# K and Q of a DiT block rotated on GpSimd instead of VectorE, with a new split of the evictions and of the absolute sums

## What was changed

- ScalarE copies all 128 rows of a K or Q result from PSUM to one of two fp32 buffers in SBUF, and this alone frees the bank. ScalarE waits for the rotation two places back before it fills a buffer again.
- GpSimd does the rotation from that buffer: three multiplications, one copy of the upper half and one addition, 512 columns each. Its loads of weights are put between the rotations by a table of units.
- TensorE waits at the start of a head for the GpSimd count `p_kq` instead of the banks.
- VectorE copies both halves of the transposed tile and takes every second absolute sum, between its maximum and its wait for the exponentials.
- The bank counts (`FREED`) and the waits that count absolute sums follow from this. `modt` is bf16 to make room.

```diff
@@ -76,7 +76,7 @@
 INDEX = {it: n for n, it in enumerate(ITEMS)}
 FREED = []
 for n, it in enumerate(ITEMS):
-    FREED.append((FREED[n - 2] if n >= 2 else 0) + (2 if it[0] in "KQ" else 1))
+    FREED.append(n // 2 + 1)
 DONE = {it: n + 1 for it, n in INDEX.items()}
 ROPE_ORDER = [n for n, it in enumerate(ITEMS) if it[0] in "KQ"]
 ROPED = {ITEMS[n]: m for m, n in enumerate(ROPE_ORDER)}
@@ -89,9 +89,19 @@
 PIECE = {pc: n for n, pc in enumerate(PIECES)}
 
 
+def piece_item(n):
+    kind, i = PIECES[n]
+    return {"k": ("K", i, 3), "q": ("Q", i, 1), "m": ("M", i // 2, 0)}[kind]
+
+
 def piece_done(n):
-    kind, i = PIECES[n]
-    return DONE[{"k": ("K", i, 3), "q": ("Q", i, 1), "m": ("M", i // 2, 0)}[kind]]
+    return DONE[piece_item(n)]
+
+
+UNIT_OF = {it: u for u in range(NU) for it in unit_items(u) if it}
+PIECES_AT = {u: [n for n in range(5, len(PIECES))
+                 if UNIT_OF.get(piece_item(n - 5), -1) + 1 == u] for u in range(NU)}
+NABS = 128
 
 
 def build(nc):
...
@@ -301,7 +311,7 @@
         for u in range(NU):
             for n in (2 * u + 4, 2 * u + 5):
                 if n < 256:
-                    e.wait_ge(a_abs, n - 3)
+                    e.wait_ge((a_abs, v_abs)[n % 2], (n - 4) // 2 + 1)
                     load_abs(n)
             p = (u - 4) // 2
             if u >= 4 and u % 2 == 0 and p < 60:
...
@@ -430,24 +441,47 @@
             e.dma_start(out=wob[c][:, :],
                         in_=wo_d[c].rearrange("p k n -> p (k n)")).then_inc(wo_ld[c], 16)
 
+        def rotate(kind, h, t):
+            n = INDEX[(kind, h, t)]
+            m = ROPED[(kind, h, t)]
+            src = raw[m % 2]
+            cs = slice(t * 512, (t + 1) * 512)
+            dst = part(ksb, h % 2, T) if kind == "K" else part(qsb, h % 2, OWN)
+            e.wait_ge(g_free[n % 2], FREED[n])
+            if m:
+                e.wait_ge(p_kq, m)
+            e.tensor_tensor(out=rt2[0:32, :], in0=src[32:64, :], in1=sinT[32:64, cs],
+                            op=ALU.mult).then_inc(p_rot)
+            e.tensor_tensor(out=rt2[32:64, :], in0=src[0:32, :], in1=sinT[0:32, cs],
+                            op=ALU.mult).then_inc(p_rot)
+            e.wait_ge(p_rot, 3 * m + 2)
+            e.tensor_tensor(out=src[0:64, :], in0=src[0:64, :], in1=cosT[:, cs],
+                            op=ALU.mult).then_inc(p_rot)
+            e.tensor_copy(out=dst[64:128, cs], in_=src[64:128, :])
+            e.wait_ge(p_rot, 3 * m + 3)
+            e.tensor_tensor(out=dst[0:64, cs], in0=src[0:64, :], in1=rt2[:, :],
+                            op=ALU.add).then_inc(p_kq)
+
         load_wv(0)
-        load_piece(0)
-        load_piece(1)
-        n = 2
-        for h in range(NH):
-            if h < 15:
+        for n in range(5):
+            load_piece(n)
+        for tg in range(4):
+            rotate("K", 0, tg)
+            if tg < 2:
+                rotate("Q", 0, tg)
+        for u in range(NU):
+            h = u // 8
+            if u % 32 == 0 and h < 12:
+                load_wv(h // 4 + 1)
+            for n in PIECES_AT[u]:
                 load_piece(n)
-                load_piece(n + 1)
-                n += 2
-            if h % 4 == 0 and h < 12:
-                load_wv(h // 4 + 1)
-            if h == 13:
+            if u == 104:
                 e.wait_ge(pe_g, DONE[("AV", 47, 0)])
                 load_wo(0)
                 load_wo(1)
-            for j in range(4):
-                load_piece(n)
-                n += 1
+            for it in unit_items(u):
+                if it and it[0] in "KQ":
+                    rotate(*it)
         e.wait_ge(pe_g, LAST_PROJ)
         load_wo(2)
         load_wo(3)
@@ -559,26 +593,6 @@
             e.tensor_scalar(out=xh[t % 6], in0=xt, scalar1=mv[:, 3:4], scalar2=tk[:, 0:1],
                             op0=ALU.mult, op1=ALU.add).then_inc(v_xh)
 
-        def rotate(kind, h, t):
-            n = INDEX[(kind, h, t)]
-            m = ROPED[(kind, h, t)]
-            ps = G[n % 2]
-            cs = slice(t * 512, (t + 1) * 512)
-            dst = part(ksb, h % 2, T) if kind == "K" else part(qsb, h % 2, OWN)
-            e.wait_ge(pe_g, n + 1)
-            if m:
-                b = ROPE_ORDER[m - 1]
-                e.wait_ge(g_free[b % 2], FREED[b])
-            e.tensor_tensor(out=rt1[:, :], in0=ps[0:64, :], in1=cosT[:, cs],
-                            op=ALU.mult).then_inc(v_rot)
-            e.tensor_tensor(out=rt2[0:32, :], in0=ps[32:64, :], in1=sinT[32:64, cs],
-                            op=ALU.mult).then_inc(v_rot)
-            e.tensor_tensor(out=rt2[32:64, :], in0=ps[0:32, :], in1=sinT[0:32, cs],
-                            op=ALU.mult).then_inc(v_rot)
-            e.wait_ge(v_rot, 3 * m + 3)
-            e.tensor_tensor(out=dst[0:64, cs], in0=rt1[:, :], in1=rt2[:, :],
-                            op=ALU.add).then_inc(g_free[n % 2])
-
         for t in range(4):
             ln_stats(t)
         e.wait_ge(pe_mod, 8)
...
@@ -633,15 +644,19 @@
                                         scalar1=1.0 if v == 1 else 0.0).then_inc(v_row)
 
         def unit_evict(it):
-            if it and it[0] in "KQ":
-                rotate(*it)
-            elif it and it[0] == "M":
+            if it and it[0] == "M":
                 add_row(it[1])
 
         def copy_t(u):
-            e.wait_ge(pe_t, 2 * u + 1)
-            e.tensor_copy(out=ptr4[:, 0:8, u % 4 * 128:(u % 4 + 1) * 128],
-                          in_=TB[0].rearrange("p (k s) -> p k s", k=8)).then_inc(v_tc)
+            for hf in range(2):
+                e.wait_ge(pe_t, 2 * u + hf + 1)
+                e.tensor_copy(out=ptr4[:, 8 * hf:8 * hf + 8, u % 4 * 128:(u % 4 + 1) * 128],
+                              in_=TB[hf].rearrange("p (k s) -> p k s", k=8)).then_inc(v_tc)
+
+        def abs_sum(n):
+            e.wait_ge(abs_ld[n % 4], 16 * (n // 4 + 1))
+            e.tensor_reduce(out=accw[:, n:n + 1], in_=part(absr, n % 4, 1024), axis=AX.X,
+                            op=ALU.add, apply_absolute_value=True).then_inc(v_abs)
 
         for u in range(NU):
             e.wait_ge(pe_s, u + 1)
@@ -652,6 +667,7 @@
                                 scalar1=SCALE_S).then_inc(v_bias)
             if u:
                 unit_evict(unit_items(u - 1)[1])
+            abs_sum(2 * u + 1)
             e.wait_ge(a_exp, u + 1)
             e.reciprocal(out=lsum[:, 4 + u % 4:5 + u % 4],
                          in_=lsum[:, u % 4:u % 4 + 1]).then_inc(v_rec)
...
@@ -923,9 +940,10 @@
             ps = G[n % 2]
             e.wait_ge(pe_g, n + 1)
             if it[0] in "KQ":
-                kind, h, t = it
-                dst = part(ksb, h % 2, T) if kind == "K" else part(qsb, h % 2, OWN)
-                e.activation(out=dst[64:128, t * 512:(t + 1) * 512], in_=ps[64:128, :],
+                m = ROPED[it]
+                if m >= 2:
+                    e.wait_ge(p_kq, m - 1)
+                e.activation(out=raw[m % 2][:, :], in_=ps[:, :],
                              func=AF.Identity).then_inc(g_free[n % 2])
             elif it[0] == "V":
                 _, g, t = it
@@ -962,12 +980,6 @@
             e.wait_ge(ld, cnt)
             e.activation(out=buf, in_=buf, func=AF.Abs, accum_out=accw[:, n:n + 1]).then_inc(a_abs)
 
-        def copy_t(u):
-            e.wait_ge(pe_t, 2 * u + 2)
-            e.activation(out=ptr4[:, 8:16, u % 4 * 128:(u % 4 + 1) * 128],
-                         in_=TB[1].rearrange("p (k s) -> p k s", k=8),
-                         func=AF.Identity).then_inc(a_tc)
-
         for u in range(NU):
             if u:
                 evict(unit_items(u - 1)[1])
@@ -978,11 +990,8 @@
                          bias=nm[:, 4 + u % 4:5 + u % 4], scale=SCALE_S,
                          accum_out=lsum[:, u % 4:u % 4 + 1]).then_inc(a_exp)
             evict(unit_items(u)[0])
-            if u:
-                copy_t(u - 1)
-            for n in (2 * u, 2 * u + 1):
-                abs_sum(n, part(absr, n % 4, 1024), abs_ld[n % 4], 16 * (n // 4 + 1))
-        copy_t(NU - 1)
+            n = 2 * u
+            abs_sum(n, part(absr, n % 4, 1024), abs_ld[n % 4], 16 * (n // 4 + 1))
         evict(("AV", 63, 0))
 
         def norm2(tt):
@@ -1124,8 +1133,7 @@
             if p % 16 == 0:
                 for b, cnt in enumerate(freed_for([("V", h // 4, t) for t in range(16)])):
                     e.wait_ge(g_free[b], cnt)
-            e.wait_ge(v_tc, 2 * p + 2)
-            e.wait_ge(a_tc, 2 * p + 2)
+            e.wait_ge(v_tc, 4 * p + 4)
             for kk in range(NKC):
                 i = e.matmul(G[n % 2][:, 0:256],
                              vs[:, kk * 512 + (h % 4) * 128:kk * 512 + (h % 4 + 1) * 128],
@@ -1159,9 +1167,7 @@
         def scores(u):
             h, i = u // 8, u % 8
             if i == 0:
-                for b, cnt in enumerate(freed_for([("K", h, t) for t in range(4)]
-                                                  + [("Q", h, t) for t in range(2)])):
-                    e.wait_ge(g_free[b], cnt)
```

(23 more changed lines are left out.)

## What the kernel has to compute

```python
q, k, v = (proj(wq), proj(wk), proj(wv))
q1r = q1 * cos + rotate_half(q1) * sin      # first 64 dimensions; the others pass unchanged
att = softmax(einsum('bhqd,bhkd->bhqk', q, k) / sqrt(HD))
y = att @ v
x = x + ga * (y @ wo.T)

def weight_quant(w):
    scale = 1.0 / clip(mean(abs(w)), EPS, None)     # over the whole of w
    return clip(round(w * scale), -1, 1) / scale
h = silu(bitlinear(x, w1)) * bitlinear(x, w2)
x = x + gb * bitlinear(h, w3)
```

## Where the time went without the edit

| what | value |
|---|---|
| timed, two runs | 3099.79 and 3370.12 us (median 3234.95) |
| profiled execution: its own time, its span | 3076.33 us, 3074.8 us |
| first to last scores matmul (128 units) | 280.2 to 1419.9 us |
| 280 to 1140 us (860 us): PE, DVE, ACT, POOL busy | 720.9, 592.3, 575.6, 41.1 us; granted clock 0.97; DMA 0.70 busy |
| 1140 to 1432 us (292 us): PE, DVE, ACT, POOL busy | 169.0, 174.1, 173.3, 11.4 us; granted clock 0.83; DMA 0.78 busy |
| longest DMA pieces of the chain of waits after 1140 us, all into absr | 38.12, 12.36, 15.38, 29.84, 14.71 us |
| L648 maximum (DVE), L977 exponentials (ACT), x128 each | 2285 and 1967 ns |
| L659 scaling (DVE) of pex, SBUF to SBUF, 470 to 1400 us | 753 ns |
| L963 absolute sum (ACT) | 1055 ns and 199 ns for the read of the accumulator |
| L928 eviction of the upper half of K or Q (ACT) | 592 ns |
| TensorE idle released by the last operation of a rotation (L579), 470 to 1400 us, all rows | 103.1 us |
| L768 (DVE, SBUF to SBUF, feed-forward part) min, median, max | 678, 693, 2849 ns |

### Profiler output for the unedited kernel

The page is one execution under the profiler, slowest core; times in us unless marked ns, Lnnn a source line. Parts: engine busy times, 40 slices in busy tenths (PEclk is TensorE's granted clock), DMA queues, the critical chain, the costliest instruction groups (busy, mean ns, idle before and its releaser), DMA issues.

```text
span 3074.8 us, 40596 instructions; the slowest of 8 cores (3053.9 to 3074.8 us)
## 1 busy us (share of the span) xinstructions
PE 2484.8 (81%) x13740; PEld 1252.4 (41%) x14000; DVE 1989.6 (65%) x2502; ACT 1595.5 (52%) x2019; POOL 294.6 (10%) x189
## 2 busy tenths in 40 slices
PE   0177888888888886746676999999999995789998
PEld 0143444444444443423332444444444442334444
DVE  2576667766666665754775777777777766963343
ACT  0123666666766665754335666666666652224332
POOL 0000000000000000000121122221222220000000
PEclk9989999999999998887887999999999996999999
DMA  9935666866696568786214767667666654345663
GB/s 183 198 120 111 167 160 168 195 169 171 162 216 166 158 168 171 195 188 198 95 72 167 234 226 235 228 227 233 224 234 227 232 178 150 105 158 176 205 195 120
DMA packets 152459, 552.23 MB, mean 180 GB/s; under 512 B 16944, under 2 KB 24752, under 8 KB 145600
## 3 DMA queue, kind: packets, MB, share of 16 engines
q1 hardware_dynamic: 136128, 465.73, 46.0%
q0 software_dynamic: 16128, 83.89, 16.8%
HBM read 612.71 MB, written 20.74 MB: 206 GB/s over the span
## 4 chain that ended last, share of the span: by engine, by line
PE 58%; DVE 22%; DMA 7%; issue 7%; ACT 2%; another core or an unknown queue 1%; SPq 1%; DVEq 1%; POOL 0%; ACTq 0%; POOLq 0%
PE PA L1251 14%; PE PC L1251 7%; PE PB L1251 7%; PE PC L1108 6%; PE PC L1115 6%; PE PA L1288 4%; DVE nm L648 4%; DMA absr<-w 4%; DVE qt L835 2%; PE PC L1130 2%; PE PC L1288 2%; PE PB L1288 2%; PE PA L1168 2%; PE PA L1227 2%; PE PB L1178 2%
## 5 line engine op out<-in xcount | busy, mean ns | idle before, releaser
L768 DVE TENSOR_SCALAR tern<-wld 128x1024 bf16<-128x1024 f32 x384 | 373.0, 994 | 412.1 <-ACT wld L1041 306.3
L1041 ACT ACTIVATE wld<-wld,cst,rws 128x1024 f32<-128x1024 f32 x384 | 461.0, 1231 | 343.4 <-DMA wld<-w 342.0
L1251 PE MATMUL PA<-q,tern 128*128 128x512 bf16 x2007 | 446.0, 380 | 7.1 <-DVE tern L772 5.0
L977 ACT ACTIVATE pex<-PA,nm 128x2048 bf16<-128x2048 f32 x128 | 251.8, 1967 | 292.3 <-DVE nm L651 272.3
L1115 PE MATMUL PC<-h_sb,wrg 128*128 128x512 bf16 x1486 | 354.4, 389 | 32.4 <-DVE ksb L579 27.6
L648 DVE TENSOR_REDUCE nm<-PA 128x1 f32<-128x2048 f32 x128 | 292.4, 2285 | 110.7 <-PE PA L1168 110.7
L1251 PEld LDWEIGHTS PA<-q,tern 128*128 128x128 bf16 x2048 | 200.9, 98 | 247.1 <-issue 6.9
L963 ACT ACTIVATE absr<-absr 128x1024 f32<-128x1024 f32 x256 | 268.0, 1055 | 56.3 <-DMA absr<-w 56.0
L1288 PE MATMUL PA<-tern,hff 128*128 128x512 bf16 x1004 | 240.9, 392 | 39.8 <-DVE hff L838 37.7
L467 POOL TENSOR_TENSOR sqacc<-sqacc,ubuf 128x1024 f32<-128x1024 f32 x64 | 195.7, 3058 | 720.0 <-ACT ubuf L1050 720.0
L1108 PE MATMUL PC<-wvb,h_sb 128*128 128x512 bf16 x983 | 227.1, 379 | 25.8 <-DVE qsb L579 16.8
(11 more groups left out here) (188 smaller groups left out, 3162.9 us busy)
## 6 DMA issues: line engine op xcount, KB each, us to landing
wld<-w SPq DMA_DIRECT2D x512, 512.0 KB, 5.1
absr<-w SPq DMA_DIRECT2D x256, 512.0 KB, 5.3
wrg<-wmr POOLq DMA_DIRECT2D x64, 512.0 KB, 11.3
mring<-wmc POOLq DMA_DIRECT2D x8, 2048.0 KB, 50.4
xrg<-x SPq DMA_DIRECT2D x16, 1024.0 KB, 8.4
wvb<-wv POOLq DMA_DIRECT2D x4, 2048.0 KB, 19.0
wrg<-wk POOLq DMA_DIRECT2D x16, 512.0 KB, 6.3
wrg<-wq POOLq DMA_DIRECT2D x16, 512.0 KB, 9.8
```

The source lines that it names most:

```text
L768: e.tensor_scalar(out=part(tn, hf, 1024), in0=part(wld, ring_of(tau, hf) % 4, 1024), scalar1=MAGIC, scalar2=-1.0, op0=ALU.subtract, op1=AL ...
L977: e.activation(out=part(pex, u % 2, 2048), in_=PA[:, :], func=AF.Exp, bias=nm[:, 4 + u % 4:5 + u % 4], scale=SCALE_S, accum_out=lsum[:, u ...
L1041: e.activation(out=part(wld, n % 4, 1024), in_=part(wld, n % 4, 1024), func=AF.Identity, scale=rws[:, col:col + 1], bias=cst[:, 2:3]).then ...
L1251: i = e.matmul(part(us[f % 2], th, 512), part(tn, kc, 128), q12[:, kc * OWN + th * 512:kc * OWN + (th + 1) * 512], start=(kc == 0), stop=( ...
```

## Timing with the edit

Change in run time: -2.9%.

The changed kernel took 3002.27 us in the median of its runs, the kernel before 3097.3 us. The ratio is 0.9705 with a 95% interval of 0.9667 to 0.9743, so 2.9 per cent faster, about 91 us (0.0295 x 3097). The two medians contain a few disturbed runs; the ratio does not. The profiled spans are 3074.8 us before and 2993.0 us after, 81.8 us apart.

What follows compares the result with a forecast made beforehand. Up to 1140 us TensorE, 84% busy, waited for banks held by VectorE's rotation and for exponentials; afterwards absolute-sum loads set the pace. 86 - 38 - 5 = 43 us saved from 3100 us gave 3055 us, range 2980 to 3155 us.

Steps and rivals of the forecast that it cites:

- the main mechanism: Attention: ScalarE evicts a bank in about 0.6 us, so most of TensorE's 103 us of waits for VectorE's rotation can go.
- GpSimd takes back 38 us through the scaling and the bias: Attention: VectorE's scaling, and perhaps the small bias, lose about 0.4 us per unit to GpSimd's rotation, 38 us.
- 0.9 us saved per unit, 86 us in 96 units: First 96 attention units: ideally 0.9 us saved each, 86 us; VectorE's loop needs about 7.5 us, TensorE 7.7 us.
- Little gained after 1140 us, since loads limit the pace there: Attention after 1140 us: absolute-sum loads limit the pace and the change moves no bytes, so little gain expected.
- Late rotations cost about 5 us: First and last heads of attention: rotations that come late cost about 5 us.
- Moving one copy and one absolute sum to VectorE: Attention units: VectorE gains a 0.68 us copy and a 1.14 us absolute sum, which fits its idle time during exponentials.

## Afterwards

### Why the prediction was wrong in size

The forecast was 3055 us, 43 us saved and most likely no change beyond 2 per cent; the kernel became 91 us faster (ratio 0.9705, 0.9667 to 0.9743). The direction and the main mechanism were right. One term of the sum, what GpSimd takes back from VectorE, was far too large.

**Main cause.** The rotation of K and Q left VectorE. Attention runs in units of 128 queries, eight for each head. Before, VectorE ran four operations of about 0.68 us for each of six K or Q results in a head, and TensorE waited for a PSUM bank that they still held. With the rotation on GpSimd as the only move the kernel took 0.9649 of the time before (0.9624 to 0.9674) and a head without loads of V weights 60.7 us instead of 71.9. With the bank freed early by ScalarE but the rotation still on VectorE it took 0.9969 (0.9938 to 1.0) and a head 68.7 us. So the bank by itself brings only 3.2 of the 11.2 us per head, and 8.0 us come when VectorE is relieved of the rotation too. In that second kernel VectorE also copies the upper half of each result, 2.7 us more per head, so at least 5.3 us are due to the load that it had before.

**"GpSimd takes back 38 us through the scaling and the bias": this step failed.** It reasoned from a VectorE operation in the feed-forward part that met a GpSimd operation and ended only with it, and priced that at 0.4 us in every one of 96 units. The collision exists, but not in every unit. In the changed kernel 30 of the 128 scalings of the exponentials were held up by an operation of a rotation, by 0.5 us in the mean (from 753 ns to at most 1661 ns), which makes 0.12 us per unit. The order goes both ways. In one unit the scaling starts 0.3 us ahead of a multiplication, keeps its 0.75 us, and the multiplication takes 1.43 us instead of 1.15. In another the scaling starts while a multiplication is running, takes 1.55 us and ends 0.55 us after it. The first order comes about at the start of a rotation, since ScalarE starts both: the scaling at the end of the exponentials, the rotation with the copy out of the bank, 0.6 us long, that follows them. The second comes about further on in a rotation, or when the scaling is late. A rotation is over in about 5.3 us plus gaps; the forecast had 7.5 us, from an operation on 128 partitions and 1024 columns. The bias, 128x1, was never held up:

```profile
L666 DVE TENSOR_SCALAR nm<-nm x128: 153/153/155, 285.7 to 1341.1; 128x1 f32<-128x1 f32 x128
```

It shows minimum, median and maximum in ns, and they agree, though 64 of the 128 started while an operation of a rotation was running. The Trainium skill, "SBUF — State Buffer", section "Who interferes with whom", says that GpSimd and a VectorE instruction in a two-port mode exclude each other for a whole instruction, and that whoever issues first wins. For the large scaling the trace agrees in both orders; the 128x1 bias never showed it.

What this costs the kernel was measured by leaving the rotation out. The steady heads 9 to 11 then took 184.29 us against 185.23 us, 0.04 us per unit. Heads 0 to 11 took 753.7 us against 765.0 us in the mean of the eight cores, 11 us or 0.12 us per unit, where the forecast had 38 us. In the steady heads the loss is mostly hidden, since TensorE has become the limit: with the rotation as the only move it was busy for 172.87 of the 181.99 us of heads 9 to 11.

**"0.9 us saved per unit, 86 us in 96 units": the sum was near, its parts were not.** In the nine heads without loads of V weights 80.7 us were saved in 72 units, 1.12 us each. In the three others nothing was saved on the slowest core (208.85 us before, 208.42 after), and 8 us in the mean of the eight cores. Together that is 81.1 us, or about 92 us before GpSimd's 11 us are taken off. That it comes near 86 us is luck: a gain that was not counted and a loss that was not counted nearly cancel. The part that was missing from the 0.9 us is the clock. Before, TensorE's pauses for the rotation were followed by slow stretches:

```profile
1002.39 5.30 PE L1115 MATMUL PC<-h_sb,wrg 128*128 128x512 bf16 x15 [2.36 <-DVE ksb L579]
1007.52 1.03 PE L1168 MATMUL PA<-ksb,qsb 128*128 128x512 bf16 x4
1008.39 3.62 PE L1115 MATMUL PC<-h_sb,wrg 128*128 128x512 bf16 x16
```

This is the timeline of TensorE in the kernel before, in head 10. After an idle 1.09 us before 997.23 and 2.36 us before 1002.39, fifteen matmuls took 5.30 us where sixteen take 3.62. The granted clock by stretches of 4 us shows it too (us, busy, granted clock, DMA share, GB/s):

```profile
999.00:1003.00 4.00, 1.64 (x20) 0.94 0.22 80
1003.00:1007.00 4.00, 3.95 (x12) 0.63 0.48 160
1007.00:1011.00 4.00, 4.00 (x21) 1.00 0.26 104
```

A clock of 0.63 over 4 us is a mixture of the two levels, 2.4 and 1.2 GHz. Over heads 9 to 11 the granted clock was 0.95 before and 1.00 after, and TensorE's busy time for the same number of recorded matmuls fell from 182.24 to 170.63 us. So about 11.6 of the 30.4 us saved there came from the clock and 18.8 us from less waiting; the clock rows say nearly the same, 0.05 of 215.66 us being 10.8 us. The forecast counted waits only.

**What ate the gain in heads 0, 4 and 8** was not in the forecast. There 4 MB of V weights come in at once, and the tiles of w, whose absolute values are summed, are late. With the later V weights not loaded, heads 4 and 8 took 61.65 and 62.07 us instead of 69.42 and 69.37. The total did not follow (0.9698), since two cores ran the first two heads at a lower clock there. In the changed kernel it is VectorE that waits for the late tiles, up to 8.9 us, with its absolute sum ahead of the scaling:

```profile
DVE accw L658 <- DMA absr<-w: 35.1, 16, 8.9
```

This is from the waits of VectorE, 283 to 1052 us after the change. But the new place of the absolute sum is not the cause. With the rotation as the only move, and all absolute sums on ScalarE, heads 4 and 8 took 66.5 and 66.4 us in the mean of the eight cores, against 67.4 and 67.7 us with the change, and ScalarE waited up to 8.3 us for a tile. Before, these loads were hidden: the DMA engines were busy for 0.98 and 0.95 of heads 4 and 8, and those heads took 71.4 and 71.5 us in the mean, hardly more than the others (70.6 us).

**"Little gained after 1140 us, since loads limit the pace there" held for the time, and the reason only in part.** Heads 12 to 15 took 286.5 us instead of 292.6. With the rotation as the only move they took 273.2 us in the mean of the eight cores, where the kernel before took 286.3 and the change 284.5 us. So 13 us could be gained there with the same loads.

**"Late rotations cost about 5 us" was too much.** The first unit started 2.0 us later than before on the slowest core, 283.30 instead of 281.35 us, and 0.3 us later in the mean of the eight. TensorE waited for a GpSimd rotation only once, 6.7 us before that unit, and in no later head. Without any rotation the first unit starts 7.9 us earlier, at 275.36 us.

With the two terms as measured on the changed kernel the forecast's sum becomes 86 - 11 - 2 = 73 us, and 6 us more in heads 12 to 15 make 79 us; the profiled spans are 81.8 us apart.

**Moving one copy and one absolute sum to VectorE** was counted as free since it fits in VectorE's idle time. It costs 1.1 us per head: 61.7 us with it, 60.7 without. The idle time was there, but in some units the copy is what the next matmuls wait for:

```profile
PE PC L1138 <- DVE ptr L653: 8.9, 6, 1.7
PE PA L1174 <- ACT pex L989: 2.2, 6, 0.4
```

These are TensorE's waits in heads 9 to 11 of the changed kernel. With the rotation as the only move the same two waits are 6.2 and 0.4 us in the same heads:

```profile
PE PC L1140 <- DVE ptr L652: 6.2, 6, 1.4
PE PA L1176 <- ACT pex L987: 0.4, 1, 0.4
```

The two account for 4.5 us; the three heads are 3.2 us apart.

### What to carry to other kernels

When two engines hold each other up, count in how many units their operations meet and which of them starts first, and price the delay by that; then ask how much of it lies on the path, since another engine may have become the limit. When a pause of TensorE is removed, add what the clock gives back, read from matmul durations just after such pauses. When a stretch stays slow after a change, look at it in a kernel without the suspected part before blaming that part: here the heads with late tiles were as long with the absolute sums on ScalarE as with half of them on VectorE.
